# Preln attention and FFN layer on eight cores: tanh and exponential over pairs of key blocks, keys normalised ahead of transposing

### Which function is being tuned?

```python
# x: (4, 4096, 2048); 16 heads of 128, 4 key groups; DFF 5504; 8 experts, rank 8
h = layernorm(x)
q, k, v = h @ Wq.T, h @ Wk.T, h @ Wv.T
q = rope(rmsnorm(q)); k = rope(rmsnorm(k))           # over 128 per head
att = q @ k.T / sqrt(128);  att = where(causal, att, -inf)
att = softmax(50 * tanh(att / 50))
x = x + (att @ v) @ Wo.T + bo
h = layernorm(x)
gate = h @ W_gate + lora(h) + expert_lora(h)         # up alike
x = x + down(silu(gate) * up)                        # down with its loras too
```

### What was edited?

A step is now a pair of key blocks. Two score matmuls fill a tensor of 128x1024 over two neighbouring PSUM banks, and one tanh and one exp go over its 1024 columns. This one tensor takes every pair's scores, where before two banks took blocks in turn; exp has two buffers of 1024 columns (four of 512 before), tanh two of 1024 (three of 512 before). The tanh needs one scale for both blocks, so the keys are multiplied by their rms factor on GpSimd ahead of the transpose, as the queries are, and `kr` goes. The mask and the closing of a unit go over both blocks or banks in one instruction each. `Pace` has new costs (1.0 for a wide activation, 0.585 for a narrow one before) and models the mask and the closing; the mask has an item of its own in the plan. Statistics and normalisation on VectorE are split into quarters between parts. The identity and the row of weights have semaphores of their own, Wk is loaded ahead of Wv, and three more x loads go ahead of the other constants.

```diff
-NE = 4
-NTH = 3
+NE = 2
...
-STEPS = [(j, g, kc) for j in range(NJ) for g in range(G) for kc in range(2 * j + 2)]
-NSTEP = len(STEPS)
-STEP0 = {(j, g): n for n, (j, g, kc) in enumerate(STEPS) if kc == 0}
-
-
-def masked(n):
-    j, g, kc = STEPS[n]
-    return kc >= 2 * j
+PAIRS = [(j, g, p) for j in range(NJ) for g in range(G) for p in range(j + 1)]
+NPAIR = len(PAIRS)
+PAIR0 = {(j, g): n for n, (j, g, p) in enumerate(PAIRS) if p == 0}
...
-            self.act = self.act + 0.585
-            self.edone[n] = self.act + (1.6 if masked(n) else 0.0)
+            self.act = max(self.act, self.pdone.get(n - NE, 0.0)) + 1.0
+            self.edone[n] = self.act + 0.1
...
-            if self.allowed(n) and n - self.np < NE and (n < 2 or self.tdone.get(n - 2, 1e9) <= self.pe):
+            if self.allowed(n) and n - self.np < 3 and (n < 1 or self.tdone[n - 1] <= self.pe):
                 self.items.append(("s", n))
-                self.pe += 0.216
-                self.act = max(self.act, self.pe + 0.1) + 0.585
+                self.pe += 0.432
+                self.act = max(self.act, self.pe + 0.1) + 1.0
                 self.tdone[n] = self.act + 0.1
                 self.exp(n - 1)
...
-                if self.edone.get(n, 1e9) + 0.3 <= self.pe:
-                    self.items.append(("p", n))
-                    self.pe += 0.23
-                    self.np += 1
-                    if last(n):
-                        self.fin[unit_of(n)] = self.pe
-                    moved = True
+                if self.edone.get(n, 1e9) <= self.pe:
+                    if last(n) and n not in self.mdone:
+                        self.items.append(("k", n))
+                        self.mdone[n] = self.pe + 1.5
+                        moved = True
+                        continue
+                    if self.value_at(n) <= self.pe:
+                        self.items.append(("p", n))
+                        self.pe += 0.46
+                        self.pdone[n] = self.pe
+                        self.np += 1
+                        if last(n):
+                            self.fin[unit_of(n)] = self.pe
+                        moved = True
+
+    def value_at(self, n):
+        at = self.edone[n]
+        if last(n):
+            at = max(at, self.mdone.get(n, 1e9))
+        if opens(n):
+            at = max(at, self.fin.get(unit_of(n) - 1, -9.0) + 2.0)
+        return at
...
-        pb = [es.enter_context(nc.psum_tensor(f"pb{i}", [128, 512], F32)) for i in range(8)]
-        trb = [pb[2][:].bitcast(BF16), pb[7][:].bitcast(BF16)]
+        ps_s = es.enter_context(nc.psum_tensor("ps_s", [128, 1024], F32))
+        ps_t0 = es.enter_context(nc.psum_tensor("ps_t0", [128, 512], F32))
+        ps_v = es.enter_context(nc.psum_tensor("ps_v", [128, 1024], F32))
+        ps_u = es.enter_context(nc.psum_tensor("ps_u", [128, 1024], F32))
+        ps_t1 = es.enter_context(nc.psum_tensor("ps_t1", [128, 512], F32))
+        pb = [ps_s[:, 0:512], ps_s[:, 512:1024], ps_t0[:, 0:512], ps_v[:, 0:512], ps_v[:, 512:1024],
+              ps_u[:, 0:512], ps_u[:, 512:1024], ps_t1[:, 0:512]]
+        trb = [pb[2].bitcast(BF16), pb[7].bitcast(BF16)]
...
-        eb = sb(sA, "eb", [128, NE * 512], BF16)
-        th = sb(sA, "th", [128, NTH * 512], F32)
+        eb = sb(sA, "eb", [128, NE * 1024], BF16)
+        th = sb(sA, "th", [128, 2 * 1024], F32)
...
+            e.dma_start(idb[:], idb_in).then_inc(idb_ld, 16)
             for n in range(4):
                 x_load(e, n)
-            e.dma_start(idb[:], idb_in).then_inc(const_ld, 16)
             tab_load(e, 0)
             for k in range(2):
                 e.dma_start(wr[:, k * 256:(k + 1) * 256], wrow[k][None, :].broadcast_to([128, 256])
-                            ).then_inc(const_ld, 16)
+                            ).then_inc(wr_ld, 16)
             for n in range(4, 6):
+                x_load(e, n)
+            for n in range(6, 9):
...
-            if kind == "k":
-                po(e.tensor_scalar(r8[:, 0:4], r8[:, 4:8], 1e-6, KSCALE, op0=ALU.add, op1=ALU.mult))
-                pwt(e)
-                slot = TILES[i][1]
-                e.tensor_tensor(kr[:, slot * 4:slot * 4 + 4], r8[:, 0:4], pw[:, 8:12],
-                                op=ALU.pow).then_inc(krd, 1)
-            else:
-                po(e.tensor_scalar(r8[:, 0:4], r8[:, 4:8], 1e-6, 1.0, op0=ALU.add, op1=ALU.mult))
-                pwt(e)
-                po(e.tensor_tensor(r8[:, 4:8], r8[:, 0:4], pw[:, 8:12], op=ALU.pow))
-                pwt(e)
-                e.wait_ge(rad_, NKQ[u] + 1)
-                if NKQ[u] >= 2:
-                    e.wait_ge(trd, turn[("t", KQ[NKQ[u] - 2])] + 1)
-                e.tensor_tensor(kst[NKQ[u] % 2].rearrange("p (h z) -> p h z", h=4),
-                                ta_of(u).rearrange("p (h z) -> p h z", h=4),
-                                r8[:, 4:8].unsqueeze(2).broadcast_to([128, 4, 128]),
-                                op=ALU.mult).then_inc(qsd, 1)
+            po(e.tensor_scalar(r8[:, 0:4], r8[:, 4:8], 1e-6, 1.0, op0=ALU.add, op1=ALU.mult))
+            pwt(e)
+            po(e.tensor_tensor(r8[:, 4:8], r8[:, 0:4], pw[:, 8:12], op=ALU.pow))
+            pwt(e)
+            e.wait_ge(rad_, NKQ[u] + 1)
+            if NKQ[u] >= 2:
+                e.wait_ge(trd, turn[("t", KQ[NKQ[u] - 2])] + 1)
+            e.tensor_tensor(kst[NKQ[u] % 2].rearrange("p (h z) -> p h z", h=4),
+                            ta_of(u).rearrange("p (h z) -> p h z", h=4),
+                            r8[:, 4:8].unsqueeze(2).broadcast_to([128, 4, 128]),
+                            op=ALU.mult).then_inc(qsd, 1)
...
                 e.dma_start(wreg[:, WK0 + k * 2048:WK0 + (k + 1) * 2048], wk[k]).then_inc(kv_ld[k], 16)
-                e.dma_start(wreg[:, WV0 + k * 2048:WV0 + (k + 1) * 2048], wv[k]).then_inc(kv_ld[k], 16)
+            for k in range(4):
+                e.dma_start(wreg[:, WV0 + k * 2048:WV0 + (k + 1) * 2048], wv[k]).then_inc(vw_ld[k], 16)
             rstd(e, 0)
             tables(e, 0)
-            rstd(e, 1)
             for g in range(G):
                 e.dma_start(wreg[:, WQ0 + g * 8192:WQ0 + (g + 1) * 8192], wq[g]).then_inc(wq_ld[g], 16)
+            rstd(e, 1)
...
-                return th[:, (n % NTH) * 512:(n % NTH) * 512 + 512]
+                return th[:, (n % 2) * 1024:(n % 2) * 1024 + 1024]
 
             def tanh(n):
-                j, g, kc = STEPS[n]
                 a.wait_ge(sd, n + 1)
-                if kc == 0 and g == 0:
-                    a.wait_ge(krd, NK[FIRST_UNIT[LAST_TILE[j]]] + 1)
-                if n >= NTH:
-                    a.wait_ge(ed, n - NTH + 1)
-                a.activation(th_of(n), pb[n % 2][:, 0:512], ACT.Tanh,
-                             scale=kr[:, kc * 4 + g:kc * 4 + g + 1]).then_inc(td, 1)
+                if n >= 2:
+                    a.wait_ge(ed, n - 1)
+                a.activation(th_of(n), ps_s[:, :], ACT.Tanh, scale=1.0 / KSCALE).then_inc(td, 1)
...
-                    a.activation(eb[:, (m % NE) * 512:(m % NE) * 512 + 512], th_of(m), ACT.Exp,
+                    a.activation(eb[:, (m % NE) * 1024:(m % NE) * 1024 + 1024], th_of(m), ACT.Exp,
                                  scale=50.0).then_inc(ed, 1)
...
+            y4 = ps_v[:, :].rearrange("p (b c) -> p b c", b=2)[:, :, 0:2 * VS].rearrange("p b (h z) -> p b h z", z=VS)
+            vo(v.tensor_scalar_add(zt[:, 0:4].rearrange("p (b h) -> p b h", b=2), y4[:, :, :, 128],
+                                   float((T - 256 * (j + 1)) * EXPM50)))
             vw(v)
             vo(v.reciprocal(cst[:, u * 4:u * 4 + 4], zt[:, 0:4]))
             vw(v)
             if u > 0:
                 v.wait_ge(y_st, 16 * u)
-            for b in range(2):
-                ins = v.tensor_tensor(yo[:, b * 256:(b + 1) * 256].rearrange("p (h z) -> p h z", h=2),
-                                      pb[3 + b][:, 0:2 * VS].rearrange("p (h z) -> p h z", z=VS)[:, :, 0:128],
-                                      cst[:, 4 * u + 2 * b:4 * u + 2 * b + 2].unsqueeze(2).broadcast_to([128, 2, 128]),
-                                      op=ALU.mult)
-            ins.then_inc(yrd, 1)
+            v.tensor_tensor(yo[:].rearrange("p (b h z) -> p b h z", b=2, h=2), y4[:, :, :, 0:128],
+                            cst[:, 4 * u:4 * u + 4].rearrange("p (b h) -> p b h", b=2)
+                            .unsqueeze(3).broadcast_to([128, 2, 2, 128]),
+                            op=ALU.mult).then_inc(yrd, 1)
...
-            a = kc - 2 * j
-            sl = eb[:, (n % NE) * 512:(n % NE) * 512 + 512].rearrange("p (h q) -> p h q", h=4)
-            v.tensor_tensor(sl, sl, mk[:, a * 128:(a + 1) * 128].unsqueeze(1).broadcast_to([128, 4, 128]),
-                            op=ALU.min).then_inc(mkd, 1)
+            if n == 0:
+                v.wait_ge(const_ld, 64)
+            sl = eb[:, (n % NE) * 1024:(n % NE) * 1024 + 1024].rearrange("p (a h q) -> p a h q", a=2, h=4)
```

(163 more changed lines are left out.)

24 lines of the change are left out of this document (8 added, 16 removed).

### What does the profiler show before the change?

The page is one execution under the profiler, slowest core; times in us unless marked ns, Lnnn a source line. Parts: engine busy times, 40 slices in busy tenths (PEclk is TensorE's granted clock), DMA queues, the critical chain, the costliest instruction groups (busy, mean ns, idle before and its releaser), DMA issues.

```text
span 3888.2 us, 60361 instructions; the slowest of 8 cores (3874.9 to 3888.2 us)
## 1 busy us (share of the span) xinstructions
PE 3377.7 (87%) x19622; PEld 1667.9 (43%) x19622; DVE 1206.8 (31%) x2836; ACT 1419.7 (37%) x2517; POOL 531.5 (14%) x736
## 2 busy tenths in 40 slices
PE   1777888885887887767689999999999999999999
PEld 0334444443454543434334444444443444444444
DVE  1766565653455542202321111110001111111100
ACT  0236777774777789999400000000000000000000
POOL 1343433442111110000100000000000000000000
PEclk8899999997999999899989999999999999999999
DMA  8422111116344451101274444355547344345451
GB/s 156 114 64 66 52 50 57 61 47 127 83 117 104 113 115 52 46 18 48 65 132 81 75 75 81 71 92 114 126 119 128 71 80 78 72 80 98 110 117 61
DMA packets 133422, 332.05 MB, mean 85 GB/s; under 512 B 16376, under 2 KB 54200, under 8 KB 115968
## 3 DMA queue, kind: packets, MB, share of 16 engines
q0 software_dynamic: 31200, 180.38, 26.5%
q1 hardware_dynamic: 101920, 147.82, 12.8%
HBM read 436.90 MB, written 54.82 MB: 126 GB/s over the span
## 4 chain that ended last, share of the span: by engine, by line
PE 67%; issue 10%; DVE 9%; ACT 5%; DMA 2%; another core or an unknown queue 2%; POOL 2%; DVEq 1%; SPq 0%; ACTq 0%; POOLq 0%
PE pb L1407 15%; PE pb L1385 15%; PE pb L1387 15%; PE pb L1257 7%; PE pb L1299 4%; PE pb L1341 3%; PE pb L1283 3%; ACT th L811 3%; ACT eb L821 2%; DVE yo L969 1%; DMA xq<-xw 1%; PE pb L1389 1%; PE pb L1391 1%; DVE xn L915 1%
## 5 line engine op out<-in xcount | busy, mean ns | idle before, releaser
L1385 PE MATMUL pb<-wreg 128*128 128x512 bf16 x2752 | 1047.5, 381 | 9.7 <-DVE hT L1191 9.6
L1387 PE MATMUL pb<-wreg 128*128 128x512 bf16 x2752 | 1046.8, 380 | 0.0
L811 ACT ACTIVATE th<-pb,kr 128x512 f32<-128x512 f32 x1088 | 773.2, 711 | 342.0 <-PE pb L1283 332.2
L821 ACT ACTIVATE eb<-th 128x512 bf16<-128x512 f32 x1088 | 710.4, 653 | 0.0
L874 ACT ACTIVATE io<-pb 128x512 f32<-128x512 f32 x172 | 102.6, 597 | 1522.8 <-PE pb L1391 1180.4
L1299 PE MATMUL pb<-vv,eb 128*128 128x129 bf16 x4352 | 451.1, 229 | 230.7 <-DVE yo L969 110.9
L1407 PE MATMUL pb<-wreg,hT 128*128 128x512 bf16 x2752 | 607.8, 380 | 6.1 <-DVE hT L1191 5.5
L1257 PE MATMUL pb<-wreg,lnT 128*128 128x512 bf16 x2048 | 539.8, 395 | 18.3 <-DVE lnT L1067 18.1
L1299 PEld LDWEIGHTS pb<-vv,eb 128*128 128x128 bf16 x4352 | 323.7, 102 | 489.1 <-issue 384.4
L1283 PE MATMUL pb<-qa,kf 128*128 128x512 bf16 x1088 | 438.5, 404 | 48.8 <-ACT th L811 48.1
L1188 DVE SCALAR_TENSOR_TENSOR ga<-io,pb 128x512 f32<-128x512 f32 x172 | 118.3, 688 | 1025.2 <-ACT io L874 1025.1
(11 more groups left out here) (114 smaller groups left out, 2144.0 us busy)
## 6 DMA issues: line engine op xcount, KB each, us to landing
wreg<-wgu POOLq DMA_DIRECT2D x86, 1088.0 KB, 8.8
xq<-xw SPq DMA_DIRECT2D x192, 256.0 KB, 3.9
wreg<-wd POOLq DMA_DIRECT2D x40, 1024.0 KB, 17.8
xq<-bo POOLq DMA_DIRECT2D x64, 256.0 KB, 6.1
x1d<-xq SPq DMA_DIRECT2D x64, 256.0 KB, 3.0
io<-x1d SPq DMA_DIRECT2D x64, 256.0 KB, 3.6
out<-io SPq DMA_DIRECT2D x64, 256.0 KB, 2.8
wreg<-wq POOLq DMA_DIRECT2D x4, 2048.0 KB, 40.1
```

Of the source, the lines that this page charges most:

```text
L811: a.activation(th_of(n), pb[n % 2][:, 0:512], ACT.Tanh, scale=kr[:, kc * 4 + g:kc * 4 + g + 1]).then_inc(td, 1)
L821: a.activation(eb[:, (m % NE) * 512:(m % NE) * 512 + 512], th_of(m), ACT.Exp, scale=50.0).then_inc(ed, 1)
L1385: t.matmul(pb[2 * sp][:, 0:512], page(pg, cc * 128, (cc + 1) * 128), mv3, start=(cc == 0), stop=False)
L1387: t.matmul(pb[2 * sp + 1][:, 0:512], page(pg, 2048 + cc * 128, 2048 + (cc + 1) * 128), mv3, start=(cc == 0), stop=False)
```

### What were the times without the change?

| what | us |
|---|---|
| median of 3 runs | 3892.18 (3890.77 to 4311.78) |
| profiled execution, its own time | 3889.73 |
| its span (slowest core) | 3888.2 |
| PE busy over the span | 3377.7 (87%) |
| ACT busy over the span | 1419.7 (37%) |
| DVE busy over the span | 1206.8 (31%) |
| tanh of attention (line 811), 1088 instructions | 773.2 |
| exp of attention (line 821), 1088 instructions | 710.4 |
| chain that ended last: PE / issue / DVE / ACT | 67% / 10% / 9% / 5% |

### What did the forecast say?

The prediction took ScalarE to bound the late attention stretch, with TensorE busy through the untouched FFN. Gains of 63, 50 and 17 us summed to 130 us off 3892, giving 3762 us, range 3670 to 3865.

### Did it help?

Change in run time: -3.2%.

The changed kernel takes 0.9676 of the time of before, 95% interval 0.9648 to 0.9704: of 3892 us that is 126 us less, 3766 us. Its executions came out in two groups (3764.32 and 3767.41, 4167.61 and 4184.77 us); in the second, cores showed a lower granted clock, as in the slowest execution of before, and the ratio leaves such executions out.

The account below looks back on a forecast made before the run.

Parts of the forecast that it names:

- The FFN is untouched.: FFN, from 1900 us on: TensorE busy 1938 of 1988 us, not touched; the change acts ahead of it.
- A wide activation costs 0.94 us from start to start, against 0.545 for a narrow one.: ScalarE in attention: 512 more columns at 0.77 ns each add 0.39 us to the 0.545 of a narrow instruction.
- So a pair takes 1.88 us instead of 2.18, 0.30 less.: ScalarE in attention: 0.30 us less per pair, 163 us over 544 pairs if ScalarE bounded all of them.
- The late 500 us, 210 pairs, give 63 us.: Late attention stretch, where ScalarE is the bound: about 210 pairs gain 63 us.
- The other 334 pairs run beside the projections; the wide activations give half of their 100 us, 50.: Attention beside the projections, where ScalarE mostly waits for scores: half of 100 us counted, 50 us gained.
- A plan that models mask and closing of a unit, and the earlier loads of weights, 17 us.: Plan modelling mask and unit closing, with the earlier start of the weights for keys: 17 us gained together.
- The danger, the one tensor of scores.: Attention: next scores start 0.15 us after the tanh; ScalarE may wait, at worst 0.4 us a pair, 218 us lost.
- The scaling of the keys on GpSimd lies off the path.: Keys' scaling moved to GpSimd: claimed to lie off the path, with no term in the sum.

### Why the time was forecast rightly and its parts were not

The main cause of the measured outcome (0.9676 of 3892 us, 126 us less) is the plan that was made when the kernel was built: it puts more of attention beside the projections of the first pass, and lets TensorE stall less there. The plan's `Pace` reckons how long each engine takes and places the work by it. The scores of 243 of 544 pairs of key blocks go ahead of the last projection, not 218.5, and that projection comes 54 us sooner. With only the plan's pace put back (1.17 us reckoned for an activation of 1024 columns, not 1.0) the changed kernel lost 48 us; with only the plan's rules for mask and closing put back 30 us. The wide activations are the third part: with only these cut back to 512 columns it lost 40 us. With all three undone it took 1.001 of before, so the rest of the change comes to nothing in sum. Each loss is uncertain by 12 to 17 us, so their order is not settled. The plan's two parts do not need the width: with narrow activations the kernel took 3806 us with them and 3896 without.

The forecast was 3762 us (range 3670 to 3865), measured 3766. That the sum came out is luck: a term too large and two too small cancelled, and one cause of the gain stood in none of them.

- *The FFN is untouched.* It held: from the last tanh to the end 2000 us before, 2002 after.
- *A wide activation costs 0.94 us from start to start, against 0.545 for a narrow one.* It held where nothing is waited for: the exp starts 0.92 us behind the tanh.
- *So a pair takes 1.88 us instead of 2.18, 0.30 less.* This is the main step that failed. In the changed kernel an undisturbed pair takes 2.06 us, 0.12 less. The wide tanh has two buffers for its output where the narrow one had three, and so waits for the end of the exp just ahead of it on ScalarE: 1.14 us from exp to tanh. With a third buffer the pair took 1.91 us and the kernel some 17 us less. The diff showed the two buffers; the forecast did not read what a tanh with two waits for.
- *The late 500 us, 210 pairs, give 63 us.* They gave 18. From 1400 us to the last tanh a pair took 2.24 us, against 2.35 before, 0.11 less and not 0.30, for the reason just told; and as more had run earlier, only 161 pairs were left there, where it was 207.5.
- *The other 334 pairs run beside the projections; the wide activations give half of their 100 us, 50.* The term was too small, and its reasoning, ScalarE's own time, was not what acts there. At 1400 us the changed kernel was 46.5 pairs ahead, worth 109 us, against the 67 that this term and the next had for it. The lead was there at the end of the first pass, which came 54 us sooner with 24.5 more pairs ahead of it. With narrow activations it ended only 8 us later than with wide ones, so the width is hardly felt in it; the plan's order is.
- *A plan that models mask and closing of a unit, and the earlier loads of weights, 17 us.* Mis-sized: the rules alone were worth 30 us. From 300 to 900 us TensorE waited 54.9 us for the closing of a unit before the change, 4.7 after, and 59.5 with the old rules put back. The granted clock rose with it: the first pass's projection matmuls were busy for 539.8 us before, 524.5 after, and 537.7 with the old rules. The loads gave nothing: the first projection ran at 64.0 us, before at 47.6.
- *Not in the forecast at all: the pace.* The plan reckoned 1.17 us for the tanh of two blocks and as much for their exp, where the chip took 1.09 (two narrow tanhs start that far apart, with an exp between them), and so put fewer pairs beside the projections: 209 with the wide activations and the old pace, 243 with the new one. This was worth 48 us. The diff's 1.0 was read as a description and not as what places the work.
- *The danger, the one tensor of scores.* It did not bite in the late stretch. The two score matmuls started 0.15 us after the tanh's end, took 0.59 us (forecast 0.6), and were done before the exp was. Only with the third tanh buffer do the parts of that loop add up to the period, 1.91 us.
- *The scaling of the keys on GpSimd lies off the path.* Not quite: from 300 to 900 us TensorE's transposes waited 24 us for GpSimd's scaling, 7 before. What that cost the kernel no run shows.

What the Trainium skill says bears on two of these. "ScalarE: Activation LUTs", section "What ACT_TABLE_LOAD costs", gives 186 ns + 0.833 ns per column for an activation with immediate scale and bias, and 93 ns more for each operand of one value per partition. The traces agree within 17 ns: by it a tanh takes 612 and 1039 ns at 512 and 1024 columns, and 705 at 512 with one such operand; measured were 597 (narrow activations in the changed kernel), 1024, and 688 in the middle for the tanh of before, which read its scale from `kr`. "Perfetto Trace Analysis", section "Per-engine timelines", has the next instruction start its reads when the one ahead has finished executing, while a semaphore is pushed only once all bytes are written. By that rule a tanh that waits for the exp ahead loses the overlap, and the traces agree: it starts 0.09 us after the exp's end with two buffers and 0.06 us before it with three, and the exp, which waits for nothing just ahead of it, starts 0.10 us before the tanh's end.

### What carries over to other kernels?

Where a plan made at build time fixes the order of work, the numbers it reckons with are part of the kernel: too slow an estimate for one engine leaves that engine idle, as its work is put late, and an unmodelled wait stalls the engine that runs in order. When two operations alternate on one engine through buffers, count which instruction frees the buffer: if it is the one directly ahead, the two no longer overlap, and widening them while cutting the number of buffers gives part of the gain back. And a total that comes out right proves nothing about its terms; first and last starts of a few lines say in a minute in which stretch the gain lies.

### What did the runs show of the hardware that was not expected?

Leaving out every second score matmul did not make TensorE's part of the late stretch shorter: from 1600 to 1700 us it was busy for 77.8 us with half of them gone and 70.6 with all. Its granted clock there was 0.67 in place of 0.97, with stretches at 0.50 (1.2 GHz, the lower level), and one matmul of 512 columns then took 0.59 us, as long as two at 2.4 GHz. A run that takes work from TensorE has to be read where the clock is the same; there the pair took 2.06 us as before. In the first pass it went the other way: with TensorE waiting less, from 400 to 800 us, its granted clock was 1.00, where before the change windows of 100 us there had 0.91 to 0.97.
